# Activation sums on VectorE, the offset pass on ScalarE, and weight sums in another order

**Profiler page.** The page is one execution under the profiler, slowest core; times in us unless marked ns, Lnnn a source line. Parts: engine busy times, 40 slices in busy tenths (PEclk is TensorE's granted clock), DMA queues, the critical chain, the costliest instruction groups (busy, mean ns, idle before and its releaser), DMA issues.

```text
span 1666.4 us, 34223 instructions; the slowest of 8 cores (1652.0 to 1666.4 us)
## 1 busy us (share of the span) xinstructions
PE 1477.2 (89%) x11492; PEld 814.1 (49%) x11492; DVE 1347.1 (81%) x2920; ACT 793.5 (48%) x1836; POOL 528.4 (32%) x267
## 2 busy tenths in 40 slices
PE   3789998999999998577989998898999999889897
PEld 3566666666666666233433343343444334334343
DVE  2578887988888997789789889878988987888883
ACT  3668876776777776343334223323422332342240
POOL 0000122222223338844224304413431441343234
PEclk9899999999999999878999999999999999999998
DMA  9777787678767673343541552353155246326422
GB/s 296 203 202 236 216 237 200 184 237 211 199 177 184 179 197 90 83 80 67 139 89 57 134 132 47 100 139 78 63 139 132 42 105 139 59 81 139 95 53 94
DMA packets 284189, 230.53 MB, mean 138 GB/s; under 512 B 238192, under 2 KB 238320, under 8 KB 284016
## 3 DMA queue, kind: packets, MB, share of 16 engines
q1 hardware_dynamic: 279408, 211.57, 50.9%
q0 software_dynamic: 4608, 16.78, 2.5%
HBM read 137.07 MB, written 33.55 MB: 102 GB/s over the span
## 4 chain that ended last, share of the span: by engine, by line
PE 48%; DVE 29%; issue 11%; DMA 5%; ACT 4%; SPq 1%; POOL 1%; DVEq 1%; POOLq 0%; ACTq 0%
PE f L212 25%; PE sc L212 12%; PE av L212 6%; DVE hq L233 4%; DVE fhc L253 4%; DVE hb L245 4%; DVE msc L481 3%; ACT hq L228 3%; DVE xln L235 2%; DVE xr L245 2%; PE tA L212 2%; DMA attnT<-attn 2%; PE tB L212 2%; DVE fqc L253 1%; DMA wst<-wqkv 1%
## 5 line engine op out<-in xcount | busy, mean ns | idle before, releaser
L228 ACT ACTIVATE hbuf<-hb 128x512 f32<-128x512 f32 x256 | 157.7, 628 | 488.6 <-DVE hb L245 488.5
L228 ACT ACTIVATE probs<-msc,cells 128x256 bf16<-128x256 f32 (+1 forms) x512 | 250.8, 491 | 100.3 <-DVE cells L481 97.3
L212 PE MATMUL f<-W1q,xlnT 128*128 128x512 fp8e4 x1040 | 249.2, 392 | 48.7 <-DVE hb L245 48.7
L212 PE MATMUL f<-xlnT,wqkv_sb 128*128 128x128 bf16 x4096 | 256.2, 222 | 17.8 <-ACT wqkv_sb L228 6.6
L212 PEld LDWEIGHTS f<-xlnT,wqkv_sb 128*128 128x128 bf16 x4096 | 237.8, 99 | 32.6 <-issue 32.4
L212 PE MATMUL sc<-W1q,xlnT 128*128 128x512 fp8e4 x1008 | 232.8, 384 | 21.6 <-DVE hb L245 21.6
L481 DVE CUSTOM_DVE_ANT_0 msc<-sc,masks 128x256 f32<-128x256 f32 (+1 forms) x512 | 182.4, 411 | 42.6 <-PE sc L212 34.9
L235 POOL TENSOR_SCALAR xr<-xr,nmean 128x1024 f32<-128x1024 f32 x32 | 35.8, 1118 | 526.6 <-DMA xr<-x1sp 525.4
L212 PEld LDWEIGHTS f<-W1q,xlnT 128*128 128x128 bf16 x1040 | 101.5, 100 | 184.3 <-issue 74.1
L228 ACT ACTIVATE hq<-hbuf,konst,fhc 128x1024 f16<-128x1024 f32 x128 | 148.4, 1229 | 87.9 <-DVE fhc L233 83.3
L233 DVE TENSOR_SCALAR hq<-hq 128x1024 bf16<-128x1024 f16 x128 | 180.7, 1430 | 7.3 <-ACT hq L228 7.2
(11 more groups left out here) (104 smaller groups left out, 2157.1 us busy)
## 6 DMA issues: line engine op xcount, KB each, us to landing
stg<-w1t SPq DMA_DIRECT2D x64, 512.0 KB, 7.8
stg<-w2t SPq DMA_DIRECT2D x64, 512.0 KB, 6.0
xr<-x1sp SPq DMA_DIRECT2D x64, 512.0 KB, 6.1
xr<-xc SPq DMA_DIRECT2D x32, 512.0 KB, 5.0
x1sp<-xr POOLq DMA_DIRECT2D x32, 512.0 KB, 6.6
y<-xr SPq DMA_DIRECT2D x64, 256.0 KB, 2.6
wst<-wqkv SPq DMA_DIRECT2D x24, 512.0 KB, 18.2
wst<-wout SPq DMA_DIRECT2D x8, 512.0 KB, 20.3
```

The costliest lines, as they stand in the source:

```text
L212: return op("pe", lambda e: e.matmul(out=out, lhsT=lhsT, rhs=rhs, start=start, stop=stop), waits, sig)
L228: return op("act", lambda e: e.activation(out=out, in_=in_, func=func, **kw), waits)
```

**Starting point.**

| | before |
|---|---|
| median of 3 runs | 1661.56 us (1657.48 to 1665.39) |
| profiled execution, its own time | 1667.95 us |
| span of its slowest core | 1666.4 us (cores 1652.0 to 1666.4) |
| TensorE matmuls busy | 1477.2 us, 89% |
| VectorE busy | 1347.1 us, 81% |
| ScalarE busy | 793.5 us, 48% |
| GpSimd busy | 528.4 us, 32% |
| chain that ended last | PE 48%, DVE 29%, issue 11% |
| mean granted TensorE clock, by core | 0.967 to 0.974 of full speed |

**Computes.**

```python
def bitlinear(x, W, b):
    w_scale = jnp.clip(jnp.mean(jnp.abs(W)), EPS, None)
    Wq = jnp.clip(jnp.round(W / w_scale), -1.0, 1.0) * w_scale
    x_scale = jnp.clip(jnp.max(jnp.abs(x), axis=-1, keepdims=True), EPS, None)
    xq = jnp.clip(jnp.round(x * (127 / x_scale)), -128, 127) * (x_scale / 127)
    return jnp.einsum('bnd,hd->bnh', xq, Wq) + b
h = bitlinear(x, W1, b1)            # 1024 -> 4096
h = jax.nn.gelu(h, approximate=False)
return bitlinear(h, W2, b2)         # 4096 -> 1024
# x = x + attn(layernorm(x)); x = x + ffn(layernorm(x))
```

**Modification.**

- The sums of activation blocks: S7, S2 and S5 go from GpSimd to VectorE, where S1 and S6 were; all five are issued between the groups of the first W1 stage of a pair (of the second, for the first pair; without a stage, for the last pair).
- The offset pass `unoff` goes from VectorE to ScalarE, and two of the four parts are issued before the first Gelu, two after the second.
- The bias additions on GpSimd wait for S5 of the pair; the centring of the next inputs on GpSimd is issued ahead of the first W1 stage of a pair.
- Weight sums: X6 and X7 are made from X1 and the blocks already changed; X1 is made first and X4 and X7 follow, in the last three attention tiles on GpSimd, X3 in those tiles on VectorE, and X6 at the end, after the input of tile 3 is quantized. X1 and X6 change places in memory.
- The scales of a hidden tile take four instructions on VectorE rather than six.

```diff
--- before.py
+++ after.py
@@ -71,7 +71,7 @@
     identb = sb("identb", 128, BF16)
     masks = sb("masks", 384, F32)
     konst = sb("konst", 8, F32)
-    c_eps, c_rnd = konst[:, 0:1], konst[:, 1:2]
+    c_eps, c_rnd, c_off = konst[:, 0:1], konst[:, 1:2], konst[:, 2:3]
     wsc = sb("wsc", 12, F32)
     nmean = sb("nmean", nt, F32)
     ssq = sb("ssq", nt, F32)
@@ -145,8 +145,8 @@
 
     HT = [sb("HT%d" % i, 2 * D, BF16, at=qT_at + i * 4096) for i in range(4)]
     SX = [sb("SX%d" % i, 2 * D, BF16, at=msc_at + i * 4096) for i in range(3)]
-    X1 = sb("X1", 16 * 512, F8, at=PT_at)
-    X6 = sb("X6", 16 * 512, F8, at=stg_at)
+    X6 = sb("X6", 16 * 512, F8, at=PT_at)
+    X1 = sb("X1", 16 * 512, F8, at=stg_at)
 
     with ExitStack() as ctx:
         def ps(name, n, dt):
@@ -280,6 +280,9 @@
 
         k1 = memset("pool", c_eps, 1e-5)
         k1 = memset("pool", c_rnd, RND)
+        k1 = memset("pool", c_off, -RND)
+        for c in fhc:
+            k1 = memset("pool", c[:, 4:5], 1e-5)
         tk["konst"] = k1
 
         def load_x(t):
@@ -673,8 +676,10 @@
                    ALU.mult, ALU.max, [p])
             tfree[b] = a
             tk["rws", g] = recip(wsc[:, o + 1:o + 2], wsc[:, o:o + 1], [a])
-            tk["thr", g] = ts("dve", wsc[:, o + 3:o + 4], wsc[:, o:o + 1],
-                              1.0 / 127.0, None, ALU.mult, waits=[a])
+            a = ts("dve", wsc[:, o + 3:o + 4], wsc[:, o:o + 1],
+                   1.0 / 127.0, None, ALU.mult, waits=[a])
+            tk["thr", g] = ts("dve", wsc[:, o + 4:o + 5], wsc[:, o + 3:o + 4],
+                              -1.0, None, ALU.mult, waits=[a])
 
 
         def task_pool(n):
@@ -753,7 +758,7 @@
         def add_bias(t):
             x = x1o[t % 2]
             tk["xbias", t] = tt("pool", x, x, b2b, ALU.add,
-                                [tok("b2"), tok("xo", t)])
+                                [tok("b2"), tok("xo", t), tok("S5", t // 2)])
 
         def front_max(t):
             c = fqc[t % 2]
@@ -824,27 +829,27 @@
 
         def fh(t):
             c = fhc[t % 4]
-            a = red(c[:, 4:5], c[:, 0:4], ALU.max, [tok("hmax", t, 3)])
-            a = ts("dve", c[:, 4:5], c[:, 4:5], 1e-5, None, ALU.max, waits=[a])
-            r = recip(c[:, 5:6], c[:, 4:5], [a])
-            tk["fh", t] = ts("dve", c[:, 6:7], c[:, 5:6], 127.0, None,
+            a = red(c[:, 5:6], c[:, 0:5], ALU.max,
+                    [tok("hmax", t, 3), tok("konst")])
+            r = recip(c[:, 6:7], c[:, 5:6], [a])
+            tk["fh", t] = ts("dve", c[:, 7:8], c[:, 6:7], 127.0, None,
                              ALU.mult, waits=[r])
-            a = ts("dve", c[:, 7:8], c[:, 4:5], wsc[:, 8:9], None,
-                   ALU.mult, waits=[a, tok("thr", 1)])
-            tk["s2", t] = ts("dve", c[:, 8:9], c[:, 7:8], -1.0, None,
-                             ALU.mult, waits=[a])
+
+            tk["s2", t] = tt("dve", c[:, 8:10],
+                             c[:, 5:6].to_broadcast([128, 2]), wsc[:, 8:10],
+                             ALU.mult, [a, tok("thr", 1)])
 
         def rnd(t, r):
             tk["rnd", t, r] = act(
                 hq[t % 2][:, r * 1024:(r + 1) * 1024],
                 hbuf[:, r * 1024:(r + 1) * 1024], AF.Identity,
                 [tok("fh", t), tok("hqT", t - 2, r), tok("O", nt - 1, 1)],
-                bias=c_rnd, scale=fhc[t % 4][:, 6:7])
+                bias=c_rnd, scale=fhc[t % 4][:, 7:8])
 
         def unoff(t, r):
-            tk["hq", t, r] = ts("dve", hqb[t % 2][:, r * 1024:(r + 1) * 1024],
-                                hq[t % 2][:, r * 1024:(r + 1) * 1024], -RND,
-                                None, ALU.add, waits=[tok("rnd", t, r)])
+            h = hq[t % 2][:, r * 1024:(r + 1) * 1024]
+            tk["hq", t, r] = act(hqb[t % 2][:, r * 1024:(r + 1) * 1024], h,
+                                 AF.Identity, [tok("rnd", t, r)], bias=c_off)
 
 
 
@@ -876,10 +881,9 @@
                 "S7": (SX[2], 1, 3, ALU.subtract, [tok("M7", p - 1)]),
                 "S2": (HT[2], 2, 3, ALU.add, [tok("S6", p)]),
                 "S5": (HT[1], 1, 0, ALU.add, [tok("S7", p)])}[name]
-            q = "dve" if name in ("S1", "S6") else "pool"
             if p == 0:
                 w = w + [tok("EXP", nstep - 1), tok("T", nstep - 1)]
-            tk[name, p] = tt(q, o, HT[a], HT[b], f, w + htok(p, a, b))
+            tk[name, p] = tt("dve", o, HT[a], HT[b], f, w + htok(p, a, b))
 
 
         W3 = W2q.rearrange("p (k n) -> p k n", k=32)
@@ -888,21 +892,24 @@
             return W3[:, 16 * i + 4 * c:16 * i + 4 * c + 4,
                       512 * j:512 * j + 512]
 
-        def wsum(name, c, waits=()):
+        def wsum(q, name, c, waits=()):
             def new(x):
                 return x[:, c * 2048:(c + 1) * 2048].rearrange(
                     "p (k n) -> p k n", k=4)
+            x1 = new(X1)
             o, a, b, f, w = {
-                "X6": (new(X6), blk(0, 0, c), blk(0, 1, c), ALU.add, []),
+                "X1": (x1, blk(0, 0, c), blk(1, 1, c), ALU.add, []),
                 "X3": (blk(0, 1, c), blk(0, 1, c), blk(1, 1, c), ALU.subtract,
-                       [tok("X6", c)]),
-                "X7": (new(X7), blk(1, 0, c), blk(1, 1, c), ALU.add, []),
+                       []),
                 "X4": (blk(1, 0, c), blk(1, 0, c), blk(0, 0, c), ALU.subtract,
-                       [tok("X7", c)]),
-                "X1": (new(X1), blk(0, 0, c), blk(1, 1, c), ALU.add, [])}[name]
+                       []),
+                "X6": (new(X6), blk(0, 1, c), x1, ALU.add,
+                       [tok("X3", c), tok("X1", c)]),
+                "X7": (new(X7), blk(1, 0, c), x1, ALU.add,
+                       [tok("X4", c), tok("X1", c)])}[name]
             tk[name, c] = tk[name] = op(
-                "pool", lambda e: e.tensor_tensor(out=o, in0=a, in1=b, op=f,
-                                                  saturate=False),
+                q, lambda e: e.tensor_tensor(out=o, in0=a, in1=b, op=f,
+                                             saturate=False),
                 [tok("wq", 1)] + w + list(waits))
 
 
@@ -952,7 +959,7 @@
             i = (7 * p + MS.index(name)) % 4
             for d, n, sign in INTO[name]:
                 t = 2 * p + d
-                c = 7 if sign > 0 else 8
+                c = 8 if sign > 0 else 9
                 x = xhalf(t, n)
                 tk["out", t, n] = bfree[i] = stt(
                     x, bank[i], fhc[t % 4][:, c:c + 1], x, ALU.mult, ALU.add,
@@ -1152,8 +1159,10 @@
                 load_x1(0)
                 load_bias(0)
             if t == nt - 3:
-                wsum("X6", c, [tok("task", n) for n in
-                               range(ntask - 2, ntask)])
+                wsum("pool", "X1", c, [tok("task", n) for n in
+                                       range(ntask - 2, ntask)])
+                if c % 2 == 0:
+                    wsum("dve", "X3", c // 2)
             if t == nt - 2:
                 if c == 0:
                     ln2_rstd(0, nt - 4)
@@ -1168,7 +1177,9 @@
                     xt(0)
                     for i in range(1, 5):
                         load_bias(i)
-                wsum("X3", c)
+                wsum("pool", "X4", c)
+                if c % 2 == 0:
+                    wsum("dve", "X3", 2 + c // 2)
             if late:
                 if c == 1:
                     load_x1(2)
@@ -1181,7 +1192,7 @@
                     front_q(1)
                     xt(1)
                     load_x1(3)
-                wsum("X7", c, [tok("V", lt, 1)])
+                wsum("pool", "X7", c, [tok("V", lt, 1)])
         ufree[0] = ufree[1] = tok("TTR", nstep - 1)
         av_pe(nstep - 1)
         for u in (4, 5):
@@ -1206,21 +1217,21 @@
 
         def w1_stage(t, pend, mid=None):
             if pend:
-                for r in range(4):
+                for r in range(2):
                     rnd(t - 1, r)
+                    unoff(t - 1, r)
             for u in range(8):
                 w1_pe(t, u)
                 pre_gelu(t, u)
-                if u < 4:
-                    if pend:
-                        unoff(t - 1, u)
-                        if u == 3:
-                            for v in range(4):
-                                gelu(t, v)
-                    else:
-                        gelu(t, u)
-                else:
+                if not pend or u >= 4:
                     gelu(t, u)
+                elif u < 2:
+                    gelu(t, u)
+                    rnd(t - 1, 2 + u)
+                    unoff(t - 1, 2 + u)
+                elif u == 3:
+                    gelu(t, 2)
+                    gelu(t, 3)
                 if mid is not None:
                     mid(u)
                 if u % 2 == 1 and u >= 3:
@@ -1228,12 +1239,11 @@
             hmax(t, 3)
             fh(t)
 
-        def first_sums(p):
+        def sums(p):
             def mid(u):
-                if u == 1:
-                    asum(p, "S1")
```

(36 more changed lines are left out.)

**After the run.** New time over old: 0.951, so faster.

The changed kernel took 1581.53 us (median of 4 runs, 1578.10 to 1587.66) against 1663.47 us for the kernel before: a ratio of 0.951, 95% interval 0.947 to 0.956, 82 us less. The forecast was 1610 us, and the time lies in its range.

What follows compares the result with a forecast made beforehand. In the feed-forward part, over half of the span, TensorE computes about nine tenths of the time and otherwise waits for VectorE. 1662 - 40 (pairs) - 12 (weight sums) - 4 (last pair) + 4 (attention) = 1610 us, 1578 to 1640 in 8 of 10 cases.

Steps and rivals of the forecast that it cites:

- a cost to VectorE: Pairs of tiles: VectorE loses 12.6 us a pair with the offset pass and gains three sums of 1.2 us.
- about 5 us a pair of waits of TensorE for VectorE: Feed-forward, 16 pairs of tiles: TensorE waits about 5 us a pair for VectorE, 3.6 of it in the second W1 stage.
- 40 us in all: Pairs of tiles: taking the offset pass off VectorE saves 2.5 us a pair, 40 us in all.
- keeps or grows: Product stage of the pairs: its waits, 1.3 us a pair, stay or grow, as the second tile's row maximum comes no earlier.
- the passes on ScalarE stand in front of Gelu calls: Pairs: eight passes of 1.23 us on ScalarE precede Gelu calls, so the second tile's row maximum comes no earlier.
- Moving the weight sums into attention should return about 12 us: Before the first pair: weight sums moved into attention return about 12 us; TensorE stood 14.6 us for VectorE there.
- four quantizing passes of 6 us each: Before the first pair: four quantizing passes took 6 us each beside GpSimd's weight sums.
- The 4 us that the subtractions on VectorE were to cost in attention: Attention: the sums that VectorE now makes there cost about 4 us.
- The last pair, priced at 4 us: Last pair of tiles: its sums no longer queue on GpSimd, which gives perhaps 4 us.

**Why the prediction was right, and where it was off.**

The direction and the cause were right, and the main cause is shown. In the kernel before, the offset pass ran on VectorE while GpSimd made three activation sums a pair and, behind them, the bias additions; a pass that takes 0.42 us by itself then took up to 4.2 us, 1.6 on average, and VectorE's emptying of TensorE's banks stood behind it. With the sums moved to VectorE and nothing else changed, the passes fell to 423 ns and the kernel took 1574.66 us, 0.948 of the time before (0.944 to 0.953); the full change takes 0.951 (0.947 to 0.956). The bias additions stayed on GpSimd in that run and no longer met the passes. With the offset pass moved to ScalarE and nothing else changed it took 1585.03 and 1589.59 us. Each part ends the overlap, so each brings nearly the whole gain. The forecast named the overlap, but it counted only the pass that leaves VectorE; that moving the sums would be a cure by itself was not in it, and the sums stood there as a cost to VectorE. So it had 52 us less, where 82 were measured.

The Trainium skill, page "SBUF — State Buffer", section "Who interferes with whom", says that a `tensor_scalar` in a two-port mode and a GpSimd instruction exclude each other from a shared pair of ports for a whole instruction, while `tensor_reduce` on trn2 never contends. The trace agrees on both: the pass goes from 420 ns to 3.6 us beside a sum of 4.2 us and ends 0.3 us after it, and the row maxima keep 1209 ns beside S7 (seven of them, 950 to 1550 us; 1206 beside nothing). In which mode the pass runs stands in no row.

Point by point; "the pairs" are the time from the first matmul of the first product to the last matmul, 879.3 us before and 811.3 after:

- The forecast read about 5 us a pair of waits of TensorE for VectorE and counted 2.5 of them as saved, 40 us in all. This term was mis-sized: the pairs lost 68 us. Fourteen full pairs and two products took 827.8 us before and 762.8 after, 4.6 us less for each pair. Medians of the eight cores over all the pairs say where it came from. The waits for the f banks of the W1 stages, which stood behind the offset passes, fell from 42.0 us to none; that alone is the 40. All other waits fell from 40.8 to 30.2 us, where the forecast had those of the product stage as "keeps or grows" (on the cores profiled they fell from 1.3 to 0.95 us a pair). And the clock had no term in the sum: with the long gaps gone TensorE hardly ever ran at 1.2 GHz, and what the lower clock took from the pairs, estimated from the record of the granted clock, fell from 16.3 to 3.4 us. 42.0, 10.6 and 12.9 make 65.5 of the 68. That 40 was so near the first of the three is partly luck: the forecast's own reading had 3.6 us a pair at these banks, and it gave no reason for counting only 2.5.
- That the passes on ScalarE stand in front of Gelu calls and hold back the row maximum of the second tile was right. In 500 us VectorE's row maxima waited 48.9 us for Gelu in the changed kernel, and 5.5 us with the offset pass put back on VectorE in its old place and order; TensorE waited 8.8 us for the output banks against none. With that pass put back the pairs took 788.0 us against 811.3, the whole kernel 1565.94 and 1569.23 us. So the move to ScalarE, taken with the move of the sums, loses 23 us in the pairs and gives 9 back ahead of them (45.1 us from the first rounding to the first product, against 54.2). Engine and order were put back together, so which of the two costs more is not shown.
- "Moving the weight sums into attention should return about 12 us" named the wrong step, and that 12 came near is luck. It rested on four quantizing passes of 6 us each; the trace has two of 0.75 us, one of 6.4, and one of 16.1 that lay ahead of the first rounding. The stretch from there to the first product lost 17 us (62.1 to 45.1). But the new weight sums alone left it at 62.9 us and the kernel at 1.002 of its time: they freed the quantizing pass (6.4 to 0.75 us) and put X6 on four offset passes (from 0.42 to between 3.4 and 3.7 us each). In these runs they pay only with the offset pass elsewhere: with it on ScalarE the stretch is 57.4 us with the old weight sums and 45.1 with the new; with it on VectorE, and the activation sums there too, it is 51.4 with the old and 54.2 with the new. The runs differ in smaller parts too.
- The 4 us that the subtractions on VectorE were to cost in attention can't be seen: the first rounding starts at 715.5 us before and 712.8 after, within a spread of 14 us or more between cores. The last pair, priced at 4 us, gave about 3: the 68 us less the 65 of the pairs before it.

**What to carry to other kernels.**

When an instruction's mean is several times that of its like, look in the timeline for what runs beside it; removing the neighbour cures it as well as moving the instruction, and doing both can be worse than one. A cure that shifts the neighbour in time (here X6) is worth nothing if the next victim waits there. Gaps of TensorE cost twice here, 53 us as waits and 13 us as slower matmuls after them, so look for both when you price their removal. And look at the single instructions behind a mean: 6.0 us stood for 0.75, 0.75, 6.4 and 16.1.

**What the runs showed of the hardware that was not expected.**

An instruction on two numbers per partition can be held up too. The change made the two scales of a hidden tile one `tensor_tensor` with both inputs in SBUF in place of two `tensor_scalar` (204 and 154 ns). Timeline of the changed kernel; columns: start, duration, engine, line, operation, in brackets the idle time before:
```profile
1140.91 4.66 POOL L240 TENSOR_TENSOR xr<-xr,b2b 128x1024 f32<-128x1024 f32 x2
1140.96 2.31 DVE L240 TENSOR_TENSOR fhc<-fhc,wsc 128x2 f32<-128x2 f32 x1
...
1143.20 1.40 DVE L245 SCALAR_TENSOR_TENSOR hb<-sc,fqc,b1q 128x512 f32<-128x512 f32 x2
...
1144.08 3.61 PE L212 MATMUL sc<-W1q,xlnT 128*128 128x512 fp8e4 x16 [1.55 <-DVE hb L245]
```
Beside a bias addition it takes 2.31 us, where the next one of its kind, at 1158.47 us and beside nothing, takes 0.15; TensorE then waits 1.55 us for the bank behind it. With the three sums put back on GpSimd its mean was 1278 ns over 18 of them. The page of the Trainium skill named above says in the same section that a VectorE instruction with two SBUF inputs contends with GpSimd's reads; the trace agrees, 2.31 against 0.15 us.

The sums on GpSimd hardly stretch in return: a median of 4.23 us beside the offset passes (S2 and S5 in the kernel before), 4.06 us with the passes on ScalarE.
